# A two-layer transformer block on 8 cores: new orders for every engine

## The diff under test

The same calls are made, with one exception: the `keep_busy` fillers go from 37 to 34 in all. The order of the calls on TensorE, ACT, DVE and POOL is new nearly everywhere, and so are the banks. The helper functions are untouched. The order of the maxima and duplicates in the first attention, the gate and split of layer 1, POOL's list, and the end of TensorE's list are shown.

```diff
@@ POOL
-            pool.wait_ge(setup.const, 16)
-            nc.gpsimd.tensor_copy(pick[:, :], pickcol).then_inc(setup.pick, 1)
             ln_scale(pool, A0, 1)
             weights_lo(pool, 0)
             A0.rope_sum(pool, "pool", 1, 0)
             weights_lo(pool, 1)
+            pool.wait_ge(setup.const, 16)
+            nc.gpsimd.tensor_copy(pick[:, :], pickcol).then_inc(setup.pick, 1)
...
             A0.p_causal(pool, 0, 1)
-            pool.dma_start(RF.sel[:, :, :], c_sel).then_inc(setup.sel, 16)
             A0.p_causal(pool, 0, 2)
             A0.p_causal(pool, 0, 3)
             weights_lo(pool, 4)
-            weights_lo(pool, 5)
+            pool.dma_start(RF.sel[:, :, :], c_sel).then_inc(setup.sel, 16)
             A0.p_causal(pool, 1, 0)
             A0.p_causal(pool, 1, 1)
             ln_scale(pool, F0, 0)
             A0.p_causal(pool, 1, 2)
             A0.p_causal(pool, 1, 3)
+            weights_lo(pool, 5)
             weights_lo(pool, 6)
             weights_lo(pool, 7)
             weights_lo(pool, 8)
+            ln_scale(pool, F0, 1)
             weights_lo(pool, 9)
-            ln_scale(pool, F0, 1)
...
             ln_scale(pool, F1, 0)
             ln_scale(pool, A1, 1)
-            weights_lo(pool, 13)
             F1.h_low(pool, "pool", 0, 0)
             F1.h_low(pool, "pool", 0, 1)
+            weights_lo(pool, 13)
+            F1.h_low(pool, "pool", 0, 2)
             weights_lo(pool, 14)
             weights_lo(pool, 15)
-            F1.h_low(pool, "pool", 0, 2)
+            weights_lo(pool, 16)
             F1.h_low(pool, "pool", 0, 3)
-            weights_lo(pool, 16)
+            F1.h_low(pool, "pool", 0, 4)
             weights_lo(pool, 17)
-            F1.h_low(pool, "pool", 0, 4)
+            F1.h_low(pool, "pool", 0, 5)
             weights_lo(pool, 18)
-            F1.h_low(pool, "pool", 0, 5)
@@ DVE
             ln_apply(dve, A0, 0, 0)
-            dve.wait_ge(setup.const, 16)
-            nc.vector.tensor_copy(constb[:, :], consts[:, 0:2 * P]).then_inc(setup.const_cp, 1)
             ln_apply(dve, A0, 0, 1)
...
             A0.v_rope(dve, 1, 0, 5)
+            dve.wait_ge(setup.const, 16)
+            nc.vector.tensor_copy(constb[:, :], consts[:, 0:2 * P]).then_inc(setup.const_cp, 1)
             A0.v_rope(dve, 1, 1, 6)
...
-            A0.v_max(dve, 0, 0, 4)
+            A0.v_max(dve, 0, 0, 5)
             A0.v_max(dve, 0, 1, 0)
-            A0.v_max(dve, 0, 2, 1)
+            A0.v_max(dve, 0, 2, 6)
+            A0.v_max(dve, 0, 3, 2)
+            A0.v_max(dve, 0, 4, 4)
+            A0.v_max(dve, 0, 5, 1)
             A0.v_dup(dve, 1, 0)
-            A0.v_max(dve, 0, 3, 3)
-            A0.v_max(dve, 0, 4, 4)
-            A0.v_max(dve, 0, 5, 0)
-            A0.v_max(dve, 0, 6, 2)
             A0.v_split(dve, 0, 0)
...
-            F1.v_h(dve, 0, 0, 2, 0)
-            A1.copy_qk(dve, "dve", 1, 0, 0, 6)
-            F1.v_h(dve, 0, 1, 4, 2)
-            F1.v_h(dve, 0, 2, 3, 6)
+            F1.v_h(dve, 0, 0, 1, 0)
+            F1.v_h(dve, 0, 1, 5, 6)
+            A1.copy_qk(dve, "dve", 1, 0, 0, 0)
+            F1.v_h(dve, 0, 2, 3, 1)
...
             A1.v_split(dve, 1, 0)
-            F1.v_h(dve, 0, 3, 1, 3)
-            F1.v_h(dve, 0, 4, 5, 2)
-            F1.v_h(dve, 0, 5, 4, 3)
-            A1.v_on(dve, 1, 2)
-            A1.v_oT(dve, 1, 1)
+            F1.v_h(dve, 0, 3, 2, 1)
+            F1.v_h(dve, 0, 4, 3, 6)
+            A1.v_on(dve, 1, 3)
+            F1.v_h(dve, 0, 5, 5, 6)
+            A1.v_oT(dve, 1, 3)
...
-            F1.v_h(dve, 1, 8, 1, 2)
-            F1.v_res(dve, 0, 6)
-            F1.v_h(dve, 1, 9, 5, 3)
-            F1.v_h(dve, 1, 10, 4, 1)
-            F1.v_res(dve, 1, 0)
...
+            F1.v_h(dve, 1, 5, 5, 4)
+            F1.v_res(dve, 0, 2)
+            F1.v_h(dve, 1, 6, 3, 5)
...
+            F1.v_h(dve, 1, 10, 6, 4)
+            F1.v_res(dve, 1, 1)
@@ TensorE, the end
-            F1.pe_w(pe, 1, 10, 1)
-            F1.pe_down(pe, 1, 5, 0)
-            F1.pe_down(pe, 1, 6, 0)
-            F1.pe_down(pe, 1, 7, 0)
-            F1.pe_down(pe, 1, 8, 0)
-            F1.pe_down(pe, 1, 9, 0)
-            F1.pe_down(pe, 1, 10, 0)
+            F1.pe_w(pe, 1, 10, 4)
+            F1.pe_down(pe, 1, 6, 1)
+            F1.pe_down(pe, 1, 7, 1)
+            F1.pe_down(pe, 1, 8, 1)
+            F1.pe_down(pe, 1, 9, 1)
+            F1.pe_down(pe, 1, 10, 1)
```

More of the change, by code:

```diff
@@ L1135, in _ @@
             weights_hi(act, 1)
[L1136 to L1139, removed]
+            A0.copy_qk(act, "act", 0, 1, 0, 0)
+            A0.copy_qk(act, "act", 0, 0, 0, 1)
+            A0.copy_qk(act, "act", 0, 1, 1, 3)
+            A0.copy_qk(act, "act", 0, 1, 2, 2)
+            A0.copy_qk(act, "act", 0, 0, 1, 4)
+            A0.copy_qk(act, "act", 0, 0, 2, 1)
@@ L1140, in _ @@
+            A0.copy_qk(act, "act", 0, 0, 3, 3)
+            A0.act_dup(act, 1, 0, 0)
+            A0.act_dup(act, 1, 0, 1)
             weights_hi(act, 2)
-            A0.copy_qk(act, "act", 0, 0, 2, 5)
             weights_hi(act, 3)
[L1143 to L1147, removed]
+            A0.act_dup(act, 1, 1, 1)
+            A0.act_dup(act, 1, 1, 0)
@@ L1157, in _ @@
[L1157 to L1163, removed]
+            A0.act_m(act, 0, 0, 5)
+            A0.copy_qk(act, "act", 1, 0, 2, 6)
+            A0.copy_qk(act, "act", 1, 0, 3, 2)
+            A0.act_exp(act, 0, 0, 3)
+            A0.act_exp(act, 0, 1, 5)
+            A0.act_exp(act, 0, 2, 6)
@@ L1164, in _ @@
+            A0.act_exp(act, 0, 3, 4)
+            A0.copy_qk(act, "act", 1, 1, 0, 2)
+            A0.copy_qk(act, "act", 1, 1, 1, 3)
+            A0.act_m(act, 0, 1, 1)
             A0.copy_qk(act, "act", 1, 1, 2, 5)
-            A0.act_exp(act, 0, 4, 6)
+            A0.act_exp(act, 0, 4, 3)
             A0.act_exp(act, 0, 5, 1)
-            A0.act_exp(act, 0, 6, 4)
+            A0.act_exp(act, 0, 6, 5)
             A0.act_exp(act, 0, 7, 0)
-            A0.act_exp(act, 0, 8, 3)
-            A0.act_exp(act, 0, 9, 6)
@@ L1171, in _ @@
-            A0.act_exp(act, 0, 10, 1)
-            A0.act_exp(act, 0, 11, 4)
+            A0.act_exp(act, 0, 8, 6)
+            A0.act_exp(act, 0, 9, 3)
+            A0.act_exp(act, 0, 10, 4)
+            A0.act_exp(act, 0, 11, 1)
+            A0.act_o(act, 0, 0, 3)
+            A0.act_o(act, 0, 1, 4)
+            A0.copy_qk(act, "act", 1, 1, 3, 2)
             weights_hi(act, 4)
-            A0.act_o(act, 0, 0, 5)
-            A0.act_o(act, 0, 1, 1)
-            A0.copy_qk(act, "act", 1, 1, 3, 4)
@@ L1189, in _ @@
[L1189 to L1193, removed]
-            weights_hi(act, 7)
-            act_xT(act, F0, 0, 1)
+            A0.act_oT(act, 0, 5)
+            A0.act_exp(act, 1, 2, 3)
+            A0.act_exp(act, 1, 3, 6)
+            A0.act_m(act, 1, 1, 0)
+            A0.act_exp(act, 1, 4, 1)
+            A0.act_exp(act, 1, 5, 4)
+            A0.act_exp(act, 1, 6, 3)
@@ new lines, in _ @@
+            A0.act_exp(act, 1, 7, 6)
+            A0.act_exp(act, 1, 8, 5)
+            A0.act_exp(act, 1, 9, 0)
+            A0.act_exp(act, 1, 10, 1)
+            A0.act_exp(act, 1, 11, 4)
+            weights_hi(act, 6)
+            weights_hi(act, 7)
+            act_xT(act, F0, 0, 3)
+            A0.act_o(act, 1, 0, 2)
+            A0.act_o(act, 1, 1, 6)
+            F0.act_tanh(act, 0, 0, 5)
+            F0.act_hi(act, 0, 0)
+            F0.act_tanh(act, 0, 1, 4)
+            F0.act_tanh(act, 0, 2, 2)
@@ L1196, in _ @@
+            F0.act_hi(act, 0, 1)
             weights_hi(act, 8)
[L1197 to L1200, removed]
+            A0.act_oT(act, 1, 5)
+            F0.act_tanh(act, 0, 3, 3)
+            F0.act_tanh(act, 0, 4, 6)
+            F0.act_hi(act, 0, 2)
             weights_hi(act, 9)
-            F0.act_tanh(act, 0, 1, 5)
-            F0.act_tanh(act, 0, 2, 6)
-            F0.act_hi(act, 0, 1)
@@ L1217, in _ @@
+            act_xT(act, F0, 1, 3)
             F0.act_hi(act, 0, 7)
             weights_hi(act, 10)
[L1219 to L1222, removed]
+            F0.act_tanh(act, 1, 0, 1)
+            act_xT(act, A1, 0, 4)
+            F0.act_tanh(act, 1, 1, 6)
+            F0.act_tanh(act, 1, 2, 0)
             F0.act_hi(act, 1, 0)
-            F0.act_hi(act, 1, 1)
             A1.act_dup(act, 0, 0, 0)
@@ L1268, in _ @@
+            F1.act_tanh(act, 0, 3, 2)
             weights_hi(act, 15)
-            F1.act_hi(act, 0, 1)
             F1.act_hi(act, 0, 2)
-            F1.act_tanh(act, 0, 4, 5)
-            A1.act_m(act, 1, 0, 1)
+            F1.act_tanh(act, 0, 4, 3)
+            A1.act_m(act, 1, 0, 4)
+            A1.act_exp(act, 1, 0, 6)
+            A1.act_exp(act, 1, 1, 0)
+            A1.act_exp(act, 1, 2, 1)
+            A1.act_exp(act, 1, 3, 4)
             weights_hi(act, 16)
             F1.act_hi(act, 0, 3)
-            A1.act_exp(act, 1, 0, 0)
@@ L1276, in _ @@
-            A1.act_exp(act, 1, 1, 2)
+            F1.act_hi(act, 0, 4)
+            F1.act_tanh(act, 0, 5, 5)
+            A1.act_o(act, 1, 0, 0)
```

(280 more changed lines are left out.)

564 lines of the change are left out of this document (244 added, 320 removed).

## The computation

```python
x = x + attn0(layernorm(x))    # 16 heads of 16, rope, causal softmax, 256 wide
x = x + ffn0(layernorm(x))     # silu(x @ gate) * (x @ up) @ down, inner width 1024
x = x + attn1(layernorm(x))    # 16 query heads, 4 key/value heads, biases
x = x + moe1(layernorm(x))     # 8 experts of width 176, the best 2 by score

# attention, for each head
scores = q @ k.T * scale;  att = softmax(where(causal, scores, -inf));  y = att @ v
# the gate of moe1
topk_s, topk_i = top_k(x @ Wg.T, 2);  probs = softmax(topk_s)
y = sum(w[..., e] * ((silu(x @ W1[e].T) * (x @ W2[e].T)) @ W3[e].T) for e in range(8))
```

## Where the time went without the edit

| | before |
|---|---|
| median of three runs | 180.84 us |
| the profiled execution, its own time | 181.38 us |
| its span on the slowest core (core 1) | 179.7 us |
| spans of the eight cores | 177.0 to 179.7 us |
| PE busy | 168.1 us (94%) |
| DVE busy | 126.3 us (70%) |
| ACT busy | 90.1 us (50%) |
| POOL busy | 77.5 us (43%) |
| share of the chain that ended last | PE 65%, DVE 22%, DMA 4%, issue 3%, ACT 3% |
| granted TensorE clock, slowest core | 0.998 |

### Its profile

The page is one execution under the profiler, slowest core; times in us unless marked ns, Lnnn a source line. Parts: engine busy times, 40 slices in busy tenths (PEclk is TensorE's granted clock), DMA queues, the critical chain, the costliest instruction groups (busy, mean ns, idle before and its releaser), DMA issues.

```text
span 179.7 us, 3977 instructions; the slowest of 8 cores (177.0 to 179.7 us)
## 1 busy us (share of the span) xinstructions
PE 168.1 (94%) x1495; PEld 146.8 (82%) x1495; DVE 126.3 (70%) x305; ACT 90.1 (50%) x201; POOL 77.5 (43%) x85
## 2 busy tenths in 40 slices
PE   7777998899998999999999999989899999999992
PEld 2275986787795899999989896977788999999992
DVE  0589999954766167885795587989934596882771
ACT  2153999797598645251365521366275142332340
POOL 8224199339447970205013203305788321331441
PEclk9999999999999999999999999999999999999999
DMA  4895023203320183002002200020410000000011
GB/s 142 219 304 183 3 82 108 78 4 122 131 91 0 38 213 105 4 0 88 0 4 88 89 4 0 2 88 4 109 66 4 0 0 2 4 0 0 4 58 58
DMA packets 4698, 11.21 MB, mean 62 GB/s; under 512 B 516, under 2 KB 968, under 8 KB 4680
## 3 DMA queue, kind: packets, MB, share of 16 engines
q1 hardware_dynamic: 4536, 10.25, 18.7%
q0 software_dynamic: 144, 0.72, 1.2%
HBM read 10.44 MB, written 0.52 MB: 61 GB/s over the span
## 4 chain that ended last, share of the span: by engine, by line
PE 65%; DVE 22%; DMA 4%; issue 3%; ACT 3%; POOL 1%; SPq 1%; DVEq 0%; POOLq 0%; ACTq 0%
PE bank L800 27%; PE bank L870 5%; PE bank L874 5%; PE bank L871 5%; DVE negm L585 4%; DMA prob<-w_at 4%; PE bank L429 4%; DVE x_norm L227 3%; PE bank L467 2%; PE bank L407 2%; PE bank L380 2%; DVE tokens L506 2%; PE bank L343 2%; PE bank L236 2%; PE bank L410 2%
## 5 line engine op out<-in xcount | busy, mean ns | idle before, releaser
L268 POOL TENSOR_TENSOR wff_lo<-wstage,wff_hi 128x768 fp32r<-128x768 f32 x19 | 35.1, 1858 | 23.8 <-ACT wff_hi L264 23.8
L800 PE MATMUL bank<-xT_hi,wff_hi 128*128 128x256 f32 x152 | 32.4, 294 | 0.0
L800 PE MATMUL bank<-xT_lo,wff_hi 128*128 128x256 f32 x152 | 30.5, 282 | 0.0
L800 PE MATMUL bank<-xT_hi,wff_lo 128*128 128x256 f32 x152 | 30.5, 281 | 0.0
L858 POOL TENSOR_TENSOR h_lo<-late,h_hi 128x256 fp32r<-128x256 f32 x22 | 16.2, 736 | 31.5 <-ACT h_hi L835 31.5
L835 ACT CAST h_hi<-late 128x256 fp32r<-128x256 f32 x38 | 15.3, 406 | 18.3 <-DVE late L853 10.2
L800 PEld LDWEIGHTS bank<-xT_hi,wff_hi 128*128 128x128 f32 x152 | 23.3, 189 | 1.2 <-issue 0.6
L826 ACT ACTIVATE late<-bank 128x256 f32<-128x256 f32 x38 | 14.4, 384 | 19.0 <-PE bank L800 17.2
L800 PEld LDWEIGHTS bank<-xT_lo,wff_hi 128*128 128x128 f32 x152 | 23.4, 188 | 0.0
L800 PEld LDWEIGHTS bank<-xT_hi,wff_lo 128*128 128x128 f32 x152 | 23.4, 188 | 0.0
L585 DVE TENSOR_REDUCE negm<-bank 128x2 f32<-128x512 f32 (+2 forms) x32 | 19.1, 649 | 5.2 <-PE bank L380 5.2
(11 more groups left out here) (125 smaller groups left out, 338.7 us busy)
## 6 DMA issues: line engine op xcount, KB each, us to landing
wstage<-w_moe SPq DMA_DIRECT2D x11, 384.0 KB, 3.1
wstage<-w_ff SPq DMA_DIRECT2D x8, 384.0 KB, 3.2
prob<-w_at SPq DMA_DIRECT2D x4, 256.0 KB, 6.9
sel<-c_sel POOLq DMA_DIRECT2D x1, 704.0 KB, 4.9
x_res<-x_in SPq DMA_DIRECT2D x2, 256.0 KB, 5.1
out<-x_res SPq DMA_DIRECT2D x2, 256.0 KB, 2.0
late<-wq SPq DMA_DIRECT2D x1, 256.0 KB
consts<-c_all SPq DMA_DIRECT2D x1, 200.0 KB, 3.2
```

What stands on the lines that cost most here:

```text
L268: nc.gpsimd.tensor_tensor(wff_lo[:, slot_of(n), :], wstage[:, n % STAGES, :], wff_hi[:, slot_of(n), :].bitcast(F32), ALU.subtract).then_in ...
L800: mm = pe.matmul(o, (wff_hi, wff_lo)[w_part][:, slot, c0:c0 + P], (xT_hi, xT_lo)[x_part][:, s, c * T:(c + 1) * T], start=(x_part + w_part ...
```

## A guess before measuring

The prediction took TensorE to bound the kernel over most of its length, with only idle time and slack to win. Gains of 0.8 + 0.4 + 0.6, 1.8 us, gave 179.0 us, range 176.7 to 181.4.

## Timing with the edit

New time over old: 1.035, so slower.

The changed kernel takes 1.035 times the time of the kernel before (95% interval 1.028 to 1.043): 186.7, 187.0 and 188.5 us, beside a median of 180.9 us. A fourth execution, at 199.1 us, had one die at a granted clock of 0.81 to 0.89 and is left out, as others of its kind are further on.

The account below looks back on a forecast made before the run.

Parts of the forecast that it names:

- the other side: Three weight parts in a row hold second sequence's split or low parts, new bank orders stall TensorE; 182.5 us; slower 0.17.
- TensorE bounds the kernel: Over most of the kernel's length: TensorE busy 168.1 of 179.7 us, so only idle time and hidden slack can be won.
- The gate's chain is freed, 0.8 us: Gate's last subtraction: weight part 13 moves behind two low parts of h, out of its way; 0.8 us counted in full.
- About half of the layer 1 split's wait, 0.4 us: Layer 1 split beside POOL's weight parts 14, 15 and 16: about half of TensorE's 0.8 us wait won, 0.4 us.
- The early attention, 0.6 us from the order of the maxima: Early attention, limited by DVE: six maxima before the first duplicate and a constant's cast moved away gain 0.6 us.
- no net change: Kernel's end: down projections behind the last up fall from six to five, a residual addition leaves DVE's last stretch; zero gain.

## Looking back

### Why the prediction was wrong

The prediction was 179.0 us, 1% faster, with 176.7 to 181.4 us as its range; the kernel became 3.5% slower, and at some 187 us it lies outside the range and above the 182.5 us given for the other side.

**The main cause.** A split of the maxima is two small DVE operations of 0.17 to 0.19 us each when POOL is free. The new orders put three of them under POOL's parts: the cast of the first took 1.80 us and its subtraction 0.96, the subtraction of layer 1's first sequence 1.75, and those of the second sequence 1.83 and 1.73. TensorE waited 1.9, 1.5 and 2.6 us for them, 6.0 us in all, where the kernel before had two such waits of 0.8 us. Behind the first and the last wait its granted clock fell to about half, each time on four of the eight cores. With POOL held until each split is done (a semaphore wait ahead of weight parts 3, 11 and 14), and nothing else altered, the kernel took 0.975 of the time of the kernel before instead of 1.035.

The Trainium skill describes the mechanism on the page "SBUF — State Buffer", section "Terms": VectorE and GpSimd share one pair of ports, which one of them holds for its whole instruction, while the other is blocked entirely. The trace agrees: a 16-element operation of 0.17 us took 1.75 us and ended 0.03 us after POOL's.

**"TensorE bounds the kernel."** True of the work, and it hid the risk. The 168.1 us busy said that TensorE had little idle time, not that idle time could not be added.

**"The gate's chain is freed, 0.8 us."** Right. The last subtraction took 0.18 us in the changed kernel and the wait for `wexp` is gone. It was lost in the rest.

**"About half of the layer 1 split's wait, 0.4 us."** This step failed, and with the largest of the three waits. The split of the second sequence was already under weight parts 14 and 15 in the kernel before, but only from 126.11 us on, when the first of the pair (124.68) was nearly done. The prediction saw three parts in a row in the new list and still halved the cost, where it should have asked for the worst: a split that begins with the pair loses twice. That is what happened, POOL at 129.17 and DVE at 129.21. The third of the row had no part in it: it came at 138.56, when ScalarE had made its high part. That the wait at this split was the 0.8 us of the prediction's row was luck, as that row belongs to the first split; its own was 0.85. A gain of 0.4 was forecast; the wait grew by 1.8 us instead (0.85 to 2.60).

**The early attention, 0.6 us from the order of the maxima.** The order gave what was forecast, and the first split took it away again. One 0.68 us maximum fewer stands ahead of the split, and with the splits free in both kernels the first maxima are copied 0.7 us sooner (8.2 against 8.9 us after DVE's reduction at L988, which both lists have just ahead of the maxima). But the first split now starts at 28.26 us, inside weight part 3, where in the kernel before it started at 30.77, after that part had ended, and lost 0.7 us to the shorter POOL operations behind it, with a wait of 0.8 us that the prediction took for the layer 1 split's. In the changed kernel it loses 2.4 us, and the first maxima come 9.8 us after L988 instead of 9.55: 0.2 later, not 0.6 sooner. The first three rows are the kernel before, the last is the changed one:

```profile
22.90 1.11 DVE L988 TENSOR_REDUCE prob<-late 128x64 f32<-128x256 f32 x2
30.77 0.39 DVE L598 CAST negr<-negm 128x32 fp32r<-128x32 f32 x1
31.20 0.66 DVE L600 TENSOR_TENSOR negr<-negm,negr 128x32 fp32r<-128x32 f32 x1
...
22.43 1.10 DVE L988 TENSOR_REDUCE prob<-late 128x64 f32<-128x256 f32 x2
```

**What was not looked at.** The split of layer 1's first sequence cost 0.35 us before (0.17 and 0.18), because weight part 11 ended at 95.39 us and the split began at 95.44, by 0.05 us (on the other cores of that profile by 0.04 to 0.06):

```profile
93.55 1.84 POOL L268 TENSOR_TENSOR wff_lo<-wstage,wff_hi 128x768 fp32r<-128x768 f32 x1 [9.11 <-ACT wff_hi L264]
95.44 0.17 DVE L598 CAST negr<-negm 128x16 fp32r<-128x16 f32 x1
95.64 0.18 DVE L600 TENSOR_TENSOR negr<-negm,negr 128x16 fp32r<-128x16 f32 x1
```

In the new list of ACT the high part of piece 11 stands behind one more `act_tanh`; the part came at 97.91 and met the split at 97.99. The prediction costed only the operations that were already slow, not those that had just been missed.

**The end, "no net change".** Wrong by a little: from layer 1's last attention residual to the last one it is 36.5 us before and 35.6 after, a gain of 0.8.

**The clock.** The prediction treated a wait as costing its own length and put the clock at nothing. With filler matmuls placed inside the three waits, and the splits as slow as ever, the kernel took 1.018 of the time before, not 1.035. So about 3 of the 10.8 us between the changed kernel and the one with free splits are clock. On the slowest core of the changed kernel it was 4.4 us, 1.4 after the first wait and 3.0 after the last, measured against cores that waited as long and kept their clock.

**The other side.** The strongest way to be slower named the right thing, weight parts in a row over the second sequence's split, and priced it at 182.5 us together with stalls from the new bank orders. It counted one split of three and no clock, and the bank orders cost nothing net: all of them stayed in the kernel that took 0.975. With the first split freed and the other two blocked the kernel took 184.5 us; all three made about 187.

### What to carry to other kernels

When POOL and DVE both work from SBUF, look in the lists for every short DVE operation on a critical chain and ask which POOL instruction can be running there, not only which was. An order that comes out right by 0.05 us can't be relied on. Waits on POOL until the short operations are done held it for 0.95 and 0.45 us at the first and the last split, in slack, and the three of them were worth 6% of the kernel. Hold it until the whole chain of short operations is through: a hold that ended one operation early moved the 1.6 us to the next one. A wait of TensorE can cost about as much again behind it in clock (here 1.4 us behind 1.9 and 3.0 us behind 2.6, on a core where both happened), and fillers must stand ahead of the wait that they are to fill.

### What the runs showed of the hardware

- Which DVE operations are blocked. The maxima read from PSUM are not: six of them ran in 3.67 us from 23.95, some 0.61 apart, across the start of weight part 2 on POOL at 25.95. A cast with one SBUF input (1.83 us) is blocked as well as a subtraction with two (1.75). The Trainium skill ("GPSIMD Engine Reference", "Specifications") names contention with DVE instructions that run in a 2-port mode or have two SBUF inputs. The subtraction is of the second kind; that the cast runs in a 2-port mode no run here shows, only that it is blocked.
- The same wait does not always cost clock. In one profile of the changed kernel cores 0, 3 and 7 each waited 1.92 us at the first split, within 0.15 us of the same time; from 30 to 36 us core 3 was at 0.72, cores 0 and 7 at 1.00 (rows of cores 3 and 0 below). What decides it no run here shows. It may be why the executions of the changed kernel scatter from 186.7 to 188.5 us where those with free splits stay within 176.8 to 177.5. The Trainium skill ("TensorE: Matmul & The Clock Gate", Part 1) describes two levels, 1.2 GHz after idleness and 2.4 GHz under load; matmuls 0.21 and 0.12 us apart agree.

```profile
30.00:36.00 6.00, 6.00 (x49) 4.99 (x48) 3.84 (x9) 3.84 (x8) 0.91 (x1) 0.72 0.09 32
30.00:36.00 6.00, 6.00 (x65) 4.83 (x63) 4.51 (x10) 5.35 (x11) 0.77 (x1) 1.00 0.09 35
```
